# Layer two of a two-layer graph network: six of eight tiles gathered by GpSimd and two picked by TensorE, in place of five and three

**Profiler page.** The page is one execution under the profiler, slowest core; times in us unless marked ns, Lnnn a source line. Parts: engine busy times, 40 slices in busy tenths (PEclk is TensorE's granted clock), DMA queues, the critical chain, the costliest instruction groups (busy, mean ns, idle before and its releaser), DMA issues.

```text
span 2155.2 us, 102092 instructions
## 1 busy us (share of the span) xinstructions
PE 1982.4 (92%) x37610; PEld 1780.5 (83%) x37610; DVE 1576.0 (73%) x4894; ACT 1264.1 (59%) x3208; POOL 1512.8 (70%) x1462
## 2 busy tenths in 40 slices
PE   2447999999999966999999999999999999999998
PEld 1335787888788856999999999999999999999996
DVE  6786787888788877766776777667767777677665
ACT  0026788888888845555555555555555555555554
POOL 3087777777677652777777777777777777777772
PEclk7558999999999977999999999999999999999999
DMA  2011111111111104333344333333433343333332
GB/s 81 1 31 20 26 27 27 27 29 27 24 27 27 23 6 90 85 83 82 82 86 83 83 81 87 82 83 81 86 83 83 81 87 83 83 81 86 83 83 64
DMA packets 365227, 133.32 MB, mean 62 GB/s; under 512 B 312833, under 2 KB 342631, under 8 KB 365095
## 3 DMA queue, kind: packets, MB, share of 16 engines
q1 hardware_dynamic: 320424, 85.83, 17.9%
q0 software_dynamic: 44672, 45.83, 10.6%
HBM read 123.96 MB, written 7.54 MB: 61 GB/s over the span
## 4 chain that ended last, share of the span: by engine, by line
PE 88%; DVE 6%; issue 2%; SPq 1%; ACT 1%; POOL 0%; DMA 0%; DVEq 0%; PEld 0%; PEldq 0%; ACTq 0%; POOLq 0%
PE psum L1770 20%; PE psum L1715 14%; PE psum L1572 13%; PE psum L1604 9%; PE psum L1704 8%; PE psum L1694 8%; PE psum L1728 4%; PE psum L1752 3%; PE psum L1593 3%; PE psum L1739 2%; PE psum L1583 1%; DVE work L837 1%; PE psum L1804 1%; POOL rows L676 0%; DVE Z L1199 0%
## 5 line engine op out<-in xcount | busy, mean ns | idle before, releaser
L676 POOL DMA_INDIRECT rows<-a_rows,idx x980 | 975.1, 995 | 338.3 <-issue 305.7
L1328 ACT ACTIVATE hT<-psum 128x392 bf16<-128x392 f32 x1152 | 510.7, 503 | 97.7 <-PE psum L1604 90.9
L676 POOL DMA_INDIRECT rows<-g_rows,idx x416 | 441.4, 1061 | 142.6 <-issue 125.9
L1572 PE MATMUL psum<-work,hT 128*128 128x192 bf16 x3528 | 456.7, 247 | 0.3 <-ACT hT L1328 0.3
L1398 ACT ACTIVATE Y<-psum 128x512 f16<-128x512 f32 (+1 forms) x392 | 150.0, 435 | 516.2 <-PE psum L1752 513.5
L1770 PE MATMUL psum<-edge_index,H 128*64 128x192 bf16 x9800 | 442.6, 247 | 0.0
L1770 PEld LDWEIGHTS psum<-edge_index,H 128*64 128x64 bf16 x9800 | 400.4, 110 | 4.5 <-issue 0.3
L1572 PEld LDWEIGHTS psum<-work,hT 128*128 128x128 bf16 x3528 | 324.7, 99 | 71.8 <-issue 2.2
L1604 PE MATMUL psum<-Z,lo_hi 128*128 128x392 f16 x1152 | 367.2, 340 | 4.0 <-DVE Z L981 3.8
L1146 DVE TENSOR_TENSOR msg<-psum,rows 128x320 f32<-128x320 f32 x196 | 96.3, 492 | 374.7 <-PE psum L1715 363.2
L1125 DVE TENSOR_SCALAR H<-Y,node_cmp 128x640 bf16<-128x640 f16 x980 | 311.2, 383 | 3.5 <-ACT Y L1398 0.4
(11 more groups left out here) (269 smaller groups left out, 1910.1 us busy)
## 6 DMA issues: line engine op xcount, KB each, us to landing
work<-in_edge_attr_dram SPq DMA_DIRECT2D x392, 128.0 KB
Z<-slot_code SPq DMA_DIRECT2D x196, 96.0 KB
rows<-a_rows,idx POOLq DMA_INDIRECT x980
rows<-g_rows,idx POOLq DMA_INDIRECT x416
idx<-src_by_tile SPq DMA_DIRECT2D x197, 2.5 KB
wb<-b_rows SPq DMA_DIRECT2D x196, 16.0 KB
g_rows<-Y SPq DMA_DIRECT2D x6, 256.0 KB, 2.3
a_rows<-Y SPq DMA_DIRECT2D x6, 256.0 KB, 2.3
```

The lines of the kernel that those rows point to most:

```text
L676: pool.indirect_dma_start(out=rows[:, k, t, :], out_offset=None, in_=table, in_offset=bass.IndirectOffsetOnAxis(ap=idx[:, k, t:t + 1], axis=0)
L1328: nc.scalar.activation(counts[:, j % 2, :, t * SLOTS:(t + 1) * SLOTS], psum[:, t % 4, 0:KEYS].rearrange("p (h m) -> p h m", m=SLOTS), ACT.Copy
L1572: ins = TT.matmul(psum[:, 4 + (j + 1) % 2, 0:NPART * D], counts[:, (j + 1) % 2, h, :], gtab[:, h, :, :].rearrange("p k d -> p (k d)"), sta ...
```

**Old kernel.**

- median of 3 runs: 2154.64 us (2154.14 to 2155.39)
- profiled execution: time, span: 2157.57 us, 2155.2 us
- TensorE clock granted, mean over the span: 0.951
- busy over the span: PE 1982.4 us (92%), DVE 1576.0 (73%), POOL 1512.8 (70%), ACT 1264.1 (59%)
- from 880 to 2130 us, inside layer two (1250 us): PE 1246.88, DVE 874.72, POOL 948.17, ACT 681.51; granted clock 1.00; DMA share 0.39
- indirect DMAs of layer two (L676, from `a_rows`): 980, mean 995 ns each, idle before them 338.3 us in all
- matmuls that return rows (L1715): 8820, 312.4 us busy
- matmuls that pick rows (L1770): 9800, 442.6 us busy
- DMA traffic: 133.32 MB, mean 62 GB/s

**Task.**

```python
x, src, dst, edge_x = ...            # (6250, 64) f32; 200,000 edges sorted by dst; (200000, 64) f32

h = relu(layernorm(x))               # layer one: normalised graph convolution
deg = segment_sum(ones, dst) + 1
dis = rsqrt(deg)
hw = h @ W0
agg = segment_sum(hw[src] * (dis[src] * dis[dst])[:, None], dst) + hw * (dis * dis)[:, None]
x = x + h + gelu(agg + b0)

h = relu(layernorm(x))               # layer two: a message per edge
m = concat(h[src], h[dst], edge_x)   # (200000, 192)
m = relu(m @ msg_W1 + msg_b1) @ msg_W2 + msg_b2
agg = segment_sum(m, dst)
x = x + relu(concat(agg, h) @ upd_W1 + upd_b1) @ upd_W2 + upd_b2
```

**Change tried.** PT, the number of tiles of each superblock whose source rows TensorE fetches, goes from 3 to 2; PG, those that GpSimd gathers, from 5 to 6. What is derived from PT follows: the packing and return matmuls, the width of `rank_oh`, `from_slot`, `code_row` and of the added rows, and the tables of ranks and codes (NPT from 588 to 392 tiles). RT goes from 42 to 28, so that NR stays 14. In the ranking, a tile is corrected by counts of the tiles before it in its superblock; with two tiles one such matmul is left of two.

```diff
@@ -65,7 +65,7 @@
     assert NB % 2 == 0
     NWT = 16
 
-    PT = 3
+    PT = 2
     PG = T - PT
     CAP = D
     BINS = 10
@@ -87,7 +87,7 @@
     NPICK = len(PICK_BANK)
     LEAD = 4
     NCODE = -(-NPT // P)
-    RT = 42
+    RT = 28
     RG = RT // PT
     NR = NPT // RT
     MARK = 512.0
@@ -1505,8 +1505,7 @@
                 to = psum[:, q % 4, 0:BINS * RT]
                 to_group = to.rearrange("p (g t) -> p g t", t=PT)
                 TT.matmul(to, before_me[:, :], here, start=True, stop=False)
-                TT.matmul(to_group[:, :, 1:3], ones_w[:, :], by_group[:, :, 0:2], start=False, stop=False)
-                ins = TT.matmul(to_group[:, :, 2:3], ones_w[:, :], by_group[:, :, 0:1], start=False, stop=True)
+                ins = TT.matmul(to_group[:, :, 1:2], ones_w[:, :], by_group[:, :, 0:1], start=False, stop=True)
                 if q % 2:
                     ins.then_inc(s_rank, 1)
             pe.wait_ge(s_rankc, NR // 2 + 1)
```

**Effect.** New time over old: 1.091, so slower.

The changed kernel takes 2351.57 us (median of 8, 2345.78 to 2353.1) against 2154.62 us before (median of 8): 1.091 times as long, 95% interval 1.0897 to 1.0923. It is slower. Its profiled execution took 2349.06 us with a span of 2347.2 us, 192.0 us more than the span before.

The account below looks back on a forecast made before the run. The prediction took GpSimd's gathers in layer two to become the limit, with TensorE's saving turning into idle time: 2154.6 + 226 - 15 - 5 = 2361 us, stated as 2360 us, range 2332 to 2392, with chance 0.96 of slower.

Parts of the forecast that it names:

- GpSimd becomes the limit, with 1176 gathers at 1.275 us, +226 us: Layer two: six gathers need 7.5 to 7.8 us a superblock, above TensorE's 5.93; 1499 us in all against 1274.
- GpSimd "barely under" the limit before: Layer two before the change: TensorE limits at 6.46 us a superblock, GpSimd's five gathers take 6.25 us of it.
- TensorE's own 5.93 us for a superblock: Layer two: a third of the return matmuls (0.48 us) and of the packing (0.05 us) leave TensorE's 6.46 us.
- -15 us at the end: End of layer two: GpSimd finished some 17 us before its last rows' use; as limit, about 2 us remain.
- -5 us for smaller tables ahead of layer two: Before layer two: smaller index tables give perhaps 5 us less.
- The sum: Whole kernel: 2154.6 + 226 - 15 - 5 = 2361 us.
- The strongest rival: Layer two: GpSimd's 1.25 us step is buffer waiting, six gathers fit, about 2050 us; given little, 0.03 for faster.
- A lower clock: TensorE, idle a fifth of the time, could be granted a lower clock, an upward risk; no size or chance given.

**Why the prediction was right, and where its terms were off.**

**The main cause.** Before the change GpSimd, the engine that got the work, had no room for a sixth gather. One gather of 128 rows costs it at least 0.94 us and a gap of 0.30 us, 1.27 us on average in the changed kernel, so six take 7.64 us for each superblock of 1024 edges, where TensorE needs 5.94 us. The sixth gather added to the old kernel, with nothing else changed, made it 246 us slower (2401.55 against 2155.16 us); with two of the six gathers taken out of the changed kernel (the rows of two tiles are then not fetched) it ran in 2020.93 us, 6% faster than the kernel before. TensorE's saving is real and turned into idle time: in the changed kernel TensorE is busy 397 us of 500 inside layer two, and VectorE waits 652.4 us for gathered rows.

**Right: GpSimd becomes the limit, with 1176 gathers at 1.275 us, +226 us.** Measured 1496.85 us from the first to the last issue, 1.274 us each, and +224.2 us. The value was partly luck: the prediction chose it between a stretch at the very end (1.268 us) and the mean of the kernel before, 1.30 us, without saying what made the mean longer. It was not waiting: in the kernel before no gap between two gathers of layer two is over 0.32 us, and the old kernel with a sixth gather also takes 1.301 us for each. The 1.30 us were GpSimd's own pace with three picked tiles, and 1176 of them would have been 30 us more. With two picked tiles it became 1.274. By the traces, most of that is one gather in each superblock that starts beside a VectorE comparison of 128x512 f32 and ends 0.82 us behind that comparison's end: it is held 0.22 us in the old kernel with a sixth gather and 0.085 us in the changed one, 0.13 of the 0.16 us between their superblocks. No run changed that comparison.

**Wrong in a detail: GpSimd "barely under" the limit before.** The prediction gave GpSimd's five gathers 6.25 us, at 1.25 us each, of TensorE's 6.46. Over the whole of layer two TensorE's superblock took 6.535 us (the adds of gathered rows from 859.02 to 2113.79 us, 192 superblocks) and GpSimd's 6.50 us (first gathers of superblocks 0 and 195, at 844.95 and 2112.58 us). One superblock from the middle of a trace is not the mean: the distances go from 6.4 to 6.8 us. The two engines were level to 0.5%. With TensorE's relief alone (two tiles picked, and still five gathers, so that one tile's rows are missing) the kernel took 2108.53 us, 2.2% less than before, and a superblock 6.40 us, where TensorE alone would need 5.94. Between the first and the last gather of layer two that gained only 18 us; the rest came mostly ahead of layer two.

**Right: TensorE's own 5.93 us for a superblock.** It took 5.94 us with two of the six gathers taken out, where TensorE has no idle time.

**Mis-sized: -15 us at the end.** It was -7.6 us. The prediction took GpSimd to end 17 us ahead of the use of its last rows, and about 2 us as the limit. Before, the last gather ended at 2118.5 us and the last add of rows began at 2130.65, only 12 us later; in the changed kernel that is 1.5 us. And the way from that add to the end of the span grew from 24.6 to 27.6 us (last add at 2319.61 us of 2347.2), which was not traced.

**Mis-sized: -5 us for smaller tables ahead of layer two.** It was -24.6 us in this pair of traces. Other traces with the same code ahead of layer two spread: its first gather starts at 820.33 to 826.90 us in the five with two tiles picked and at 839.68 to 844.97 us in the three with three, 20 us apart on average. The first gather of layer one already starts 14.5 us earlier (169.09 to 154.55 us). Operations on smaller tables (128x392 in place of 128x588) give part of that, here and between the layers; another part is that GpSimd's work no longer falls on VectorE's. Timeline of GpSimd and of VectorE, the kernel before:

```profile
789.18 5.24 POOL L705 TENSOR_TENSOR lo_hi<-lo_hi,tmp_e 128x2940 f16<-128x2940 f16 x1
```

```profile
789.38 5.59 DVE L1208 SCALAR_TENSOR_TENSOR Y<-s,X 128x512 f32<-128x512 f32 x1
```

and the same of the changed kernel:

```profile
765.21 3.56 POOL L705 TENSOR_TENSOR lo_hi<-lo_hi,tmp_e 128x1960 f16<-128x1960 f16 x1
```

```profile
770.68 0.69 DVE L1208 SCALAR_TENSOR_TENSOR Y<-s,X 128x512 f32<-128x512 f32 x1
```

VectorE's operation took 5.59 us instead of 0.69 and ended 0.55 us after GpSimd's; now GpSimd is through before it starts. That is 4.9 us on the path to layer two. It is no accident of one trace: it took 5.59 to 5.68 us in all three traces with three tiles picked and 0.69 us in all five with two. The Trainium skill, "SBUF — State Buffer", section "SBUF: two separate sides", calls the port pair of the two engines an exclusive lock, held for a whole instruction, which concerns VectorE operations with two inputs in SBUF beside a GpSimd operation that reads SBUF. The trace agrees with that in this pair, by its 4.9 us. No run here isolates it. Some 5 us more were gained within layer one and were not traced.

**The sum.** By the spans the growth was 192.0 us and not the 206 of the sum (226 - 15 - 5). The two terms against it came to -32.2 us in place of -20, since one was taken 7.4 us too large and the other 19.6 us too small: that their errors partly cancel is luck.

**The rivals.** The strongest rival was that GpSimd's step of 1.25 us was itself waiting for buffers, so that six gathers would fit and the kernel take 2050 us. It is refuted: no gap between two gathers was over 0.32 us before the change, and with a sixth gather added to the old kernel the step did not shrink. A lower clock did not come: the granted clock is 1.00 from 1000 to 1500 us, with TensorE a fifth of the time idle. Moving the bytes is not the limit either: with half the bytes for each row the changed kernel took 2349.12 us against 2351.57.

**What to carry to other kernels.**

Before work is moved to a less busy engine, count what one more instruction of it costs from start to start, gap included, and multiply: GpSimd was "70% busy" and full. A list of waits in which an engine shows nothing but the same short gap, here 0.30 us before each gather, tells of an engine that never rests. Take the pace of a loop from its first and last turn, not from one turn in the middle; and where two engines are level, as 6.50 and 6.54 us here, relief of one is worth little (18 us inside layer two), and load on the other costs all of it. To find what holds an instruction up, look for an operation of another engine whose end keeps a constant distance to its end: the count of overlaps named the wrong operations here.

**What the runs showed of the hardware.**

- An indirect DMA of 128 rows occupied GpSimd for at least 0.94 us and was followed by a gap of 0.30 us, with rows of 256 and of 128 bytes alike (968 and 967 ns on average, 2351.57 and 2349.12 us).
- A gather that started while VectorE compared 128x512 f32 (0.69 us, both inputs in SBUF) ended 0.82 us behind the end of that operation, or 0.944 us behind its own start where that was later (to 0.02 us in 176 of 177 cases of the changed kernel); the longest took 1.32 us there. One that started in the first 0.3 us of VectorE's add of gathered rows, which has one input in PSUM, was not lengthened (0.944 us). The rule named above, on operations with two inputs in SBUF beside a GpSimd operation that reads SBUF, would fit both, as a gather reads its indices there; no run isolates it.
- Gathers beside VectorE's f16 to bf16 one-hot operations were longer, 1.029 against 0.943 us in the kernel before, but most of that comes from the comparison just named. The Trainium skill, "SBUF — State Buffer", section "SBUF: two separate sides", says that GpSimd cannot write a DMA's descriptors while VectorE runs in a mode that takes the shared ports. At most the rest fits that, 0.06 us a superblock in the changed kernel, which vanished when four of five one-hot operations were left out; the kernel took 2351.77 us all the same, as the comparison then held its gather 0.06 us longer.
- A VectorE operation of 0.69 us (128x512 f32, both inputs in SBUF) took 5.59 us when it started 0.2 us after a GpSimd operation of 5.24 us that reads SBUF.
